# Graph network, two blocks: three of four feature blocks turned to rows by DMA in place of TensorE

### What is the reference?

```python
# x: 1250 x 512; src, dst: 21250 edges, a self loop for each node among them
def L0(x):                                     # W1: 512 x 1024, W2: 1024 x 512
    h = (1.0 + eps) * x + segment_sum(x[src], dst)
    h = relu(batch_norm(h @ W1 + b1, g1, be1))     # statistics over the 1250 nodes
    h = relu(batch_norm(h @ W2 + b2, g2, be2))
    return x + h
def L1(x):                                     # W1: 512 x 256, W2: 256 x 512
    h = relu(x @ W1 + b1) @ W2 + b2
    return h + segment_sum(h[dst], src)
x = layernorm(x + L0(x))                       # over the 512 features of a node
x = layernorm(x + L1(x))
```

### What does the change do?

The first three blocks of `xT` are split into a low and a high 16-bit plane as soon as each is ready, the low one by ScalarE (`plane_low`), the high one by VectorE (`plane_high`). Two transposing DMAs per block, SBUF to SBUF, bring the planes to rows, and two casts of ScalarE (`rows_back`) put them together as `xr`. VectorE takes the statistics of those rows in two parts, features 0 to 255 and 256 to 383 (`row_stats`); only the last block is turned by TensorE, into quarters of three PSUM banks, and gives the third part of the statistics. Root and scale are taken for tiles 0 to 3, 4 to 7, 8 and 9. `ln_apply` takes three blocks from `xr`, after the hidden rows are done, and `ln_apply_last` the fourth from PSUM. The low part of the third block (`xp_low_mid`) goes from GpSimd to VectorE, the low parts of hidden tiles 1, 3 and 5 too; the last store is one, not two. Buffers move so that the planes fit.

```diff
...
         xs = at("xs", [P, NT, D], F32, R_W + 32 * KB - NT * D * 4)
-        xT = at("xT", [P, DT, N], F32, R_XT)
+        xT = at("xT", [P, DT, N], F32, R_XT + XSHIFT)
+        xr = at("xr", [P, DT - 1, NT, P], F32, R_XT)
...
-        xpl = at("xpl", [P, DT, N], F32R, R_H0 + DT * N * 4)
+        R_XP = R_H0 - 256
+        PLANES = cdiv((DT - 1) * N * 4, 32) * 32
+        XPL = cdiv(PLANES + (N + NT * P) * 2, 32) * 32
+        xph = at("xph", [P, DT, N], F32R, R_XP)
+        xpl = at("xpl", [P, DT, N], F32R, R_XP + XPL)
+        R_PL = cdiv(R_XP + XPL + (DT - 1) * N * 4, 32) * 32
+        planes = at("planes", [P, N + NT * P], I16, R_XP + PLANES)
+        plane = [planes[:, i * N:i * N + NT * P] for i in range(2)]
+        plane_T = [at(f"plane_T{i}", [P, NT, P], I16, R_PL + i * NT * P * 2) for i in range(2)]
...
-        row_banks = (5, 6, 7)
+        RB, RT = 5, BANK // P
+        LN_SETS = [list(range(0, 4)), list(range(4, 8)), [8], [9]]
+        assert RT == 4 and NT == 10 and sorted(sum(LN_SETS, [])) == list(range(NT))
+
+        def half_of(a, i):
+            return a.bitcast(I16).rearrange("p (n i) -> p n i", i=2)[:, :, i]
+
+        def row_at(k):
+            return ps[0:rows[k], RB + k // RT, k % RT * P:k % RT * P + P]
+
+        def bank_rows(k):
+            return min(NT, (k // RT + 1) * RT)
+
+        def ln_set(k):
+            return next(i + 1 for i, ks in enumerate(LN_SETS) if k in ks)
...
 
-        UL_POOL = 6
+        UL_POOL = [0, 2, 4, 6]
+        UL_DVE = [k for k in range(NT) if k not in UL_POOL]
...
-            for k in range(NT):
+
+            def turn_back(k):
                 b = k % len(half_in)
                 if k >= len(half_in):
                     sp.wait_ge(A_set, k - len(half_in) + 1)
                 sp.dma_start_transpose(half_in[b][:, :, :], turns[:, P * k:P * k + P]).then_inc(turned[b], 16)
+
+            for k in range(len(half_in)):
+                turn_back(k)
+            for d in range(DT - 1):
+                sp.wait_ge(plane_lo, d + 1)
+                sp.wait_ge(plane_hi, d + 1)
+                if d >= 1:
+                    sp.wait_ge(xr_set, 2 * d)
+                for i in range(2):
+                    sp.dma_start_transpose(plane_T[i][:, :, :], plane[i][:, :]).then_inc(planes_T, 16)
+            for k in range(len(half_in), NT):
+                turn_back(k)
...
             for k in range(NT):
                 by, tiles = (out_pool, pool_tiles) if k in pool_tiles else (out_dve, dve_tiles)
-                r = rows[k] if k < LAST else SPLIT
                 sp.wait_ge(by, tiles.index(k) + 1)
-                sp.dma_start(out[P * k:P * k + r, :], x1[0:r, k, :]).then_inc(stored, 16)
-            sp.wait_ge(stored, 16 * (NT + 1))
+                sp.dma_start(out[P * k:P * k + rows[k], :], x1[0:rows[k], k, :]).then_inc(stored, 16)
+            sp.wait_ge(stored, 16 * NT)
...
-            for d in range(DT - 1):
+            for d in range(DT - 2):
                 xp_low(d)
...
                 nc.gpsimd.tensor_copy(a_rows(k)[0:r, :], half_in[b][0:r, 0, 0:N]).then_inc(A_set, 1)
 
-            def u_low(k):
+            def u_low(k, j):
                 r = rows[k]
                 pl.wait_ge(uh_set, k + 1)
                 nc.gpsimd.tensor_scalar(u_slot(k)[0:r, :], u_slot(k)[0:r, :], 0.0, None, ALU.max).then_inc(ur_set, 1)
-                pl.wait_ge(ur_set, k + 1)
+                pl.wait_ge(ur_set, j + 1)
                 nc.gpsimd.tensor_tensor(ul[0:r, k, :], u_slot(k)[0:r, :],
-                                        uh[0:r, k, :].bitcast(F32), ALU.subtract).then_inc(ul_set, 1)
-
-            AHEAD = 8
-            for k in range(AHEAD):
-                if k == AHEAD - 2:
-                    pl.wait_ge(xpl_last, 2)
+                                        uh[0:r, k, :].bitcast(F32), ALU.subtract).then_inc(ul_pool, 1)
+
+            for k in range(NT - 2):
                 widen(k)
-            for k in range(UL_POOL):
-                u_low(k)
-                if k in (0, 2):
-                    widen(AHEAD + k // 2)
+            pl.wait_ge(xpl_last, 2)
+            widen(NT - 2)
+            for j, k in enumerate(UL_POOL):
+                u_low(k, j)
+                if j == 0:
+                    widen(NT - 1)
             pl.wait_ge(lw2h_set, 1)
...
                     act.wait_ge(xp_set, d + j + 1)
                     nc.scalar.activation(xph[:, d, c0:c1], xT[:, d, c0:c1], ACT.Copy).then_inc(xph_set, 1)
 
+            def plane_low(d):
+                act.wait_ge(xp_set, d + 1)
+                if d >= 1:
+                    act.wait_ge(planes_T, 32 * d)
+                nc.scalar.activation(plane[0][:, 0:N], half_of(xT[:, d, :], 0), ACT.Copy).then_inc(plane_lo, 1)
+
+            def rows_back(d):
+                act.wait_ge(planes_T, 32 * (d + 1))
+                if d < DT - 2:
+                    act.wait_ge(xpl_set, d + 1)
+                else:
+                    act.wait_ge(xpl_mid, 1)
+                for i in range(2):
+                    nc.scalar.activation(half_of(xr[:, d, :, :].rearrange("p k c -> p (k c)"), i),
+                                         plane_T[i][:, :, :].rearrange("p k c -> p (k c)"), ACT.Copy).then_inc(xr_set, 1)
+
             for d in range(DT):
                 affine(HT + d)
+                if d < DT - 1:
+                    plane_low(d)
                 xp_high(d)
+                if d < DT - 1:
+                    rows_back(d)
                 if d == 1:
                     act.wait_ge(lw1c_set, 1)
                     act.wait_ge(w2l_set, HT)
                     nc.scalar.activation(lw1h[:, :, :], lws[:, :, :], ACT.Copy).then_inc(lw1h_set, 1)
 
-            def ln_root(k):
-                act.wait_ge(ln_var, k + 1)
-                r = rows[k]
-                nc.scalar.activation(ln_std[0:r, k:k + 1], ln_mv[0:r, k, 1:2], ACT.Sqrt,
-                                     bias=epsc[0:r, :]).then_inc(ln_std_s, 1)
+            def ln_root(i):
+                ks = LN_SETS[i]
+                act.wait_ge(ln_var, ks[-1] + 1)
+                r, s = rows[ks[-1]], slice(ks[0], ks[-1] + 1)
+                nc.scalar.activation(ln_std[0:r, s], ln_mv[0:r, s, 1], ACT.Sqrt, bias=epsc[0:r, :]).then_inc(ln_std_s, 1)
+
+            def ln_apply_last(k):
+                act.wait_ge(ln_aff, ln_set(k))
+                act.wait_ge(ln_var, bank_rows(k))
+                r = rows[k]
+                nc.scalar.activation(x1[0:r, k, (DT - 1) * P:D], row_at(k), ACT.Identity, bias=ln_r[0:r, k, 1:2],
+                                     scale=ln_r[0:r, k, 0:1]).then_inc(x1_last_set, 1)
 
             def ln_apply(k):
-                act.wait_ge(ln_aff, k + 1)
-                r = rows[k]
-                nc.scalar.activation(x1[0:r, k, :], ps[0:r, row_banks[k % 3], :], ACT.Identity, bias=ln_r[0:r, k, 1:2],
-                                     scale=ln_r[0:r, k, 0:1]).then_inc(x1_set, 1)
+                r = rows[k]
+                nc.scalar.activation(x1[0:r, k, 0:(DT - 1) * P].rearrange("p (d c) -> p d c", c=P), xr[0:r, :, k, :],
+                                     ACT.Identity, bias=ln_r[0:r, k, 1:2], scale=ln_r[0:r, k, 0:1]).then_inc(x1_set, 1)
 
             def u_high(k):
...
                 nc.scalar.activation(uh[0:r, k, :], u_slot(k)[0:r, :], ACT.Relu).then_inc(uh_set, 1)
 
             act.wait_ge(z_sum, BT)
-            for s in range(NT + 2):
-                if s < NT:
-                    ln_root(s)
-                if 0 <= s - 1 < NT:
-                    ln_apply(s - 1)
-                if 0 <= s - 2 < NT:
-                    u_high(s - 2)
+            ln_root(0)
+            ln_root(1)
+            u_high(0)
+            u_high(1)
+            ln_root(2)
+            ln_root(3)
+            for k in range(2, NT):
+                u_high(k)
+                ln_apply_last(k - 2)
+            ln_apply_last(NT - 2)
+            ln_apply_last(NT - 1)
             act.wait_ge(lw2_in, 16)
             nc.scalar.activation(lw2h[:, :, :], lw2s[:, :, :], ACT.Copy).then_inc(lw2h_set, 1)
+            for k in range(NT):
+                ln_apply(k)
 
             def v_high(i):
...
                 ln2_root(s)
-            act.wait_ge(out_dve, len(dve_tiles))
-            act.dma_start(out[P * LAST + SPLIT:N, :], x1[SPLIT:rows[LAST], LAST, :]).then_inc(stored, 16)
+
...
                     h0_low(i)
 
 
+            def row_stats(k, part):
+                r = rows[k]
+                v.wait_ge(xr_set, 4 + 2 * part)
+                src = xr[0:r, 0:2, k, :] if part == 0 else xr[0:r, 2, k, :]
+                nc.vector.bn_stats(ln_s[0:r, k, 6 * part:6 * part + 6], src).then_inc(row_part, 1)
+
+            def plane_high(d):
+                if d >= 1:
+                    v.wait_ge(planes_T, 32 * d)
+                else:
+                    nc.vector.memset(planes[:, 2 * N:N + NT * P], 0)
+                nc.vector.tensor_copy(plane[1][:, 0:N], half_of(xT[:, d, :], 1)).then_inc(plane_hi, 1)
+
```

(204 more changed lines are left out.)

### What did one profiled run look like?

The page is one execution under the profiler, slowest core; times in us unless marked ns, Lnnn a source line. Parts: engine busy times, 40 slices in busy tenths (PEclk is TensorE's granted clock), DMA queues, the critical chain, the costliest instruction groups (busy, mean ns, idle before and its releaser), DMA issues.

```text
span 253.9 us, 3833 instructions
## 1 busy us (share of the span) xinstructions
PE 234.4 (92%) x1463; PEld 200.6 (79%) x1463; DVE 150.2 (59%) x354; ACT 121.3 (48%) x213; POOL 93.1 (37%) x80
## 2 busy tenths in 40 slices
PE   0838999999999999999999999999999999999990
PEld 0817998778888888888888888888889986788970
DVE  1679799883965443444444255351606799936373
ACT  0635674664677075554555304060404589115372
POOL 5500000004900008465656303112096499851241
PEclk9975999999999999999999999999999999999997
DMA  3488500000077401111000295000009600000334
GB/s 109 146 257 225 127 3 0 4 0 5 3 271 250 162 3 41 41 41 44 0 0 0 76 187 82 0 3 0 0 15 165 166 3 0 0 0 3 124 124 157
DMA packets 24451, 17.99 MB, mean 71 GB/s; under 512 B 14056, under 2 KB 19213, under 8 KB 24431
## 3 DMA queue, kind: packets, MB, share of 16 engines
q1 hardware_dynamic: 23868, 17.38, 25.0%
q10 hardware_dynamic: 402, 0.20, 0.3%
q0 software_dynamic: 160, 0.13, 0.2%
HBM read 8.51 MB, written 5.92 MB: 57 GB/s over the span
## 4 chain that ended last, share of the span: by engine, by line
PE 76%; DVE 9%; POOL 6%; DMA 5%; ACT 3%; issue 1%; SPq 0%; DVEq 0%; POOLq 0%
PE ps L1142 22%; PE ps L1125 22%; PE ps L1069 17%; PE ps L1194 7%; PE ps L1212 6%; DVE hot_s L749 2%; POOL ul L470 2%; PE ps L1049 2%; DMA src_i<-in_src 2%; DMA pairs<-pair 2%; DMA run<-pairs,start_i 1%; POOL u L468 1%; PE ps L1020 1%; DVE hot_k L752 1%; DVE xl L724 1%
## 5 line engine op out<-in xcount | busy, mean ns | idle before, releaser
L838 DVE BATCH_NORM_STATS2 stats<-ps 128x6 f32<-128x500 f32 (+1 forms) x36 | 21.6, 600 | 48.9 <-PE ps L1125 25.0
L1069 PE MATMUL ps<-AT,xh 128*128 128x500 f32 (+2 forms) x120 | 43.2, 371 | 0.0
L1069 PE MATMUL ps<-AT,xl 128*128 128x500 f32 (+2 forms) x120 | 41.4, 356 | 0.0
L1125 PE MATMUL ps<-h0h,wh 128*128 128x500 f32 (+1 forms) x96 | 33.9, 353 | 0.0
L1125 PE MATMUL ps<-h0h,wl 128*128 128x500 f32 (+1 forms) x96 | 33.9, 353 | 0.0
L1125 PE MATMUL ps<-h0l,wh 128*128 128x500 f32 (+1 forms) x96 | 33.8, 352 | 0.0
L432 POOL TENSOR_TENSOR wl<-w1s,wh 128x512 fp32r<-128x512 f32 x8 | 10.1, 1302 | 47.2 <-ACT AT L507 47.2
L437 POOL TENSOR_TENSOR wl<-w2s,wh 128x512 fp32r<-128x512 f32 x8 | 11.1, 1384 | 43.9 <-ACT wh L609 43.9
L1069 PEld LDWEIGHTS ps<-AT,xl 128*128 128x128 f32 (+1 forms) x120 | 23.2, 193 | 2.7
L1069 PEld LDWEIGHTS ps<-AT,xh 128*128 128x128 f32 (+1 forms) x120 | 23.1, 193 | 2.7
L585 ACT ACTIVATE std<-mv,epsc 128x1 f32<-128x1 f32 x12 | 3.5, 295 | 44.8 <-DVE mv L839 44.8
(11 more groups left out here) (137 smaller groups left out, 509.7 us busy)
## 6 DMA issues: line engine op xcount, KB each, us to landing
turns<-half_out SPq DMA_DIRECT2D x10, 320.0 KB, 2.2
out<-x SPq DMA_DIRECT2D x9, 256.0 KB
w1s<-in_L_gnn_W SPq DMA_DIRECT2D x4, 512.0 KB, 6.0
w2s<-in_L_gnn_W SPq DMA_DIRECT2D x8, 256.0 KB, 2.7
xs<-in_x SPq DMA_DIRECT2D x1, 1280.0 KB, 7.8
xs<-in_x SPq DMA_DIRECT2D x1, 1024.0 KB
lws<-in_L_gnn_W SPq DMA_DIRECT2D x1, 512.0 KB, 5.2
lw2s<-in_L_gnn_W SPq DMA_DIRECT2D x1, 512.0 KB, 3.8
```

The lines of the kernel that those rows point to most:

```text
L838: link(nc.vector.bn_stats(stats[:, 6 * c:6 * c + 6], ps[:, zbank(t, c), 0:c1 - c0]))
L1069: last = mm(o, part[0:r, k, d * P:d * P + P], AT[0:r, k, c0:c1], start=(k == 0 and j == 0), stop=(k == NT - 1 and j == 1))
L1125: last = mm(ps[:, zbank(t, c), 0:c1 - c0], w[:, t, d * P:d * P + P], h[c][:, d, :], start=(d == 0 and j == 0), stop=(d == DT - 1 and j == 2))
```

### What were the times without the change?

| | before |
|---|---|
| median of three runs | 255.98 us |
| profiled execution, its own time | 255.75 us |
| its span | 253.9 us |
| TensorE matmul (PE) busy | 234.4 us, 92% of the span |
| VectorE (DVE) | 150.2 us, 59% |
| ScalarE (ACT) | 121.3 us, 48% |
| GpSimd (POOL) | 93.1 us, 37% |
| chain that ended last, by engine | PE 76%, DVE 9%, POOL 6%, DMA 5%, ACT 3% |
| mean granted TensorE clock | 0.975 of full speed |

### What was predicted before the run?

TensorE was taken as the limit, with one gap in its feeding. A 5.3 us ceiling less 1.4 (ScalarE's late root) and 1.3 (statistics in sets, GpSimd's part) gave 2.6 us faster: 253.4 us, range 251.7 to 257.0.

### Faster or slower?

About level: a run takes 0.38% less time than it did.

The changed kernel took 254.8 us (median of 20 runs, 253.86 to 256.14), the kernel before 255.83 us in 20 runs beside them: ratio 0.9962, 95% interval 0.9949 to 0.9975. The change gives about 1.0 us; 2.6 were forecast, and 253.4 us.

What follows compares the result with a forecast made beforehand.

Steps and rivals of the forecast that it cites:

- the matmuls that TensorE saves: Between second product and last block's second linear layer: 30 of 40 transposes go, 3.1 us; 80 neighbour matmuls need 19.0 us.
- the ceiling: Largest possible gain, 5.3 us: TensorE's 39.4 us before the last block's second linear layer shrink to 34.1 us of work.
- The other 2.2 us of the ceiling: Gain beyond the transposes: waits on VectorE, ScalarE and GpSimd, which pass 512-feature tiles through statistics, root and scaling one by one.
- the DMA route and ScalarE: Third block's cast, transposing DMAs and casts back end at 192.7 us; last block's root queues behind on ScalarE: 1.4 us lost.
- ScalarE alone: Reason given for the 1.4 us: ScalarE must take the last block's root behind the third block's casts back.
- given back: 1.4 + 1.3 us: Losses set against the 5.3 us: 1.4 for ScalarE's late root, 1.3 for statistics in sets and GpSimd's tile-by-tile part.
- the term put at 1.4 us: Loss on the path from the last block's root waiting on ScalarE behind the third block's casts, and the third block's lateness.
- the other 1.3 us: Loss at the first tile's hidden rows: statistics in sets delay them, and GpSimd's part still arrives one tile at a time.

Runs made afterwards that it cites:

- run 80: Not a follow-up run: "run" is a verb here; the changed kernel's 80 neighbour matmuls take 18.63 us.

### Why the prediction missed

**The main cause.** The change was forecast at 2.6 us faster and measured 1.0 us (255.83 to 254.8 us). The rest was lost because GpSimd, freed of one subtraction, began to widen adjacency rows at 183.94 us in place of 187.30, beside VectorE's copies, subtractions and additions in SBUF, and both engines slowed each other. With GpSimd held until VectorE had the low part of the first weights, and its casts of row tiles 6 and 7 until the low part of the last feature block was done, nothing else changed, the kernel took 252.82 us: ratio to the kernel before 0.989 (0.9858 to 0.9923), without the hold 0.9962 (0.9949 to 0.9975). That is 2.0 us in the medians, 1.8 by the ratios, and the kernel is then about 2.95 us faster than the one before.

**Right: the matmuls that TensorE saves.** The prediction put the ceiling at 5.3 us, from 30 transposes gone and waits on a pipeline that went tile by tile. Neighbour matmuls, 56 of which had waited for GpSimd until 216.08 us, now run 80 in 18.63 us without a gap (19.0 were forecast). From the end of the second product of the first graph block to the second linear layer of the second one the kernel before took 39.42 us, after the change 38.32, with GpSimd held 36.40. The other 2.2 us of the ceiling were put down to waits; the profile of the kernel before shows TensorE idle for only 0.65 us there, so most of that part is not explained by idle time.

**Near by luck: the DMA route and ScalarE.** The step put two transposing DMAs at 5.8 us and the casts back at 2.5 us, and made the root of the last feature block (the square root of its batch norm, on ScalarE) start 1.4 us late. From the end of VectorE's plane copy, 186.13 us, to the first cast back, 191.65, was 5.5 us; the casts took 3.2; the third block was 0.5 us late, not 1; the root came 4.07 us after the second product in place of 2.37, 1.7 us late. So the sum came near because its errors partly cancel. And the reason given, ScalarE alone, was half of it: leaving out only its two casts left the root at 4.08 us; leaving out only six statistics instructions of VectorE (2.0 us) left it at 4.33; leaving out both brought it to 2.21 and the kernel to 252.72 us. Two engines held the same step by about the same time.

**Wrong: VectorE has no term.** The step "given back: 1.4 + 1.3 us" has no price for VectorE, neither for the work moved to it nor for running beside GpSimd, and gives no reason for leaving it out. The high plane's copy, 0.81 us alone, took 1.72; the low part of the first weights 2.24 in place of 1.22 before; the additions into the last block 2.46 in place of 1.53 before. The last stands behind the root, so the block came 9.05 us after the second product in place of 6.47: 2.6 us late, not 1.4. The moved work by itself is the smaller part: with GpSimd held and ScalarE's two casts left out, the root still came 2.94 us after the second product, 0.6 us late.

**Wrong: a late block priced one for one.** TensorE ran out of hidden rows and stood for 2.23 us; then 12 hidden matmuls took 2.56 us, at 0.21 us each, where 0.117 is the pace at full clock, and four transposes 0.71 us in place of 0.38, with the stretch at 0.57 of the full clock. That is 1.2 + 0.3 us on top of the wait. Together with 0.17 us of waiting for the weights this is 3.9 of the 4.2 us that the ceiling lost (5.3 less 1.1): the term put at 1.4 us came to 3.9. With hidden rows of two more tiles put ahead of the transposes the stall fell to 0.24 us, the lower clock was gone and the time was 253.98 us, but the low part of the block was still awaited for 1.30 us.

**Not seen: the other 1.3 us.** They were for statistics in sets and for GpSimd's part that comes one tile at a time. In the changed kernel TensorE waits for nothing once it has the last feature block, so this term cost no visible time; with GpSimd held, TensorE waited 0.33 us for GpSimd's part.

**Outside that stretch.** Behind VectorE's last instruction the kernel before took 3.1 us, the changed one 2.7: one store stands there in place of two, a gain without a term in the sum, and not tried alone. Against it, the second product ended 0.7 us later in the profile of the changed kernel; whether the change causes that is not shown.

**How the profile shows the contention.** Instructions that slowed beside GpSimd's casts were the copy and those that read two operands from SBUF; the statistics, with one, took 2.04 us for six beside casts and 1.40 us for four with GpSimd idle, 0.34 and 0.35 us each. In the Trainium skill, the page "SBUF — State Buffer", section "Who interferes with whom", says that VectorE and GpSimd share a pair of SBUF ports, that a VectorE copy in a two-port mode contends with GpSimd for it, that a VectorE instruction with two SBUF inputs contends with a GpSimd instruction that reads SBUF, and that whichever engine comes second waits for the other's whole instruction. The trace agrees to 0.15 us, in the copy and in the first addition: the copy was free to start at 184.41 us, a cast ran from 183.94 to 185.46, and 0.81 us behind that is 186.27; the copy ended at 186.13. The first addition was free at 197.71 us, a cast ran from 197.56 to 198.79, and 0.94 us behind that, its time with GpSimd held, is 199.73; it ended at 199.58. Which mode the copy ran in no run here shows. The adjacency DMAs, which move with the hold, are not what slows VectorE: between 196 and 200 us DMAs moved 218 GB/s in the changed kernel and 217 with GpSimd held, and the additions took 2.46 and 1.53 us.

**What stays open.** The hold moved two groups of casts, those of tiles 0 to 5 and those of 6 and 7, and with them the adjacency DMAs; what each is worth was not tried. Some 2.3 us of the ceiling is still missing with GpSimd held (39.42 - 5.3 = 34.1 against 36.40); 1.2 us of it are TensorE's waits of 0.64, 0.24 and 0.33 us, and the rest was not taken apart.

### What carries over to other kernels?

When work leaves an engine, look at what that engine starts earlier and beside whom: a wait that is taken away with the old order may have been what kept two engines apart. Give every engine that receives work a term in the sum. Price VectorE's instructions with two SBUF operands, and its copies, by rows that ran beside GpSimd, not by rows that ran alone. When a step is late, follow it through both engines that feed it before naming one, and look at TensorE's granted clock behind every stall.

### What did the runs show of the hardware beyond that?

In the changed kernel a single stand of TensorE of 2.23 us was followed, 0.8 us after it ended, by some 3.3 us at about half the granted clock; with six of VectorE's statistics left out, one of 2.52 us was followed by two stretches of 4 us at 0.70 and 0.87. With ScalarE's two casts left out, two stands of 1.37 and 1.27 us, 1.7 us apart, were followed by none. The 16-bit casts of ScalarE with every second element written took 1.62 to 1.68 us for 1280 elements, those that read every second element 1.25 us for 1250.
